# ScalarE instead of VectorE converts the rounded activations of an eight-core feed-forward kernel from int16 back to fp16

### What does this kernel compute?

```python
def bit_linear(x, w):                     # rounded activations, ternary weights
    xq = act_quant(x)                     # round(x * 127/max|x|) * max|x|/127, per row
    wq = weight_quant(w)                  # -1, 0, 1 times a mean
    return einsum('bsd,hd->bsh', xq, wq)

xn = layernorm(x)                         # [16, 2048, 1024]
s = attention(xn)                         # low rank, with decay, out_scale
h = bit_linear(xn, w1)                    # 1024 -> 4096
h = silu(depthwise_conv1d(h, conv_w, conv_b))   # 3 taps along the sequence
g = silu(bit_linear(h, w2))               # 4096 -> 1024
out = x + s * g
```

### Which lines change?

The conversion leaves VectorE's `quant_h`, which keeps the multiplication alone, and becomes `as_float` in ScalarE's program. ScalarE runs it in the same step (7 to 14), after the convolution's center, the SiLU and the magnitudes of that step and ahead of the step's attention copies; the gates of the next step come behind it. Semaphores keep their counts: `qm` after the multiplication, `hq` after the conversion.

```diff
-        def quant_h(i, k, half):
+        def quant_h(i, k):
             hv = ring[i % 3][:, 4 * k:4 * k + 4, 2:GT + 2]
-            if half == 0:
-                if k == 0:
-                    v.wait_ge(S["rbe"], i + 1)
-                v.tensor_tensor(
-                    out=hv.bitcast(I16), in0=hv,
-                    in1=rb.ap().unsqueeze(1).broadcast_to([128, 4, GT]),
-                    op=ALU.mult).then_inc(S["qm"], 1)
-            else:
-                v.wait_ge(S["qm"], 8 * i + k + 1)
-                v.tensor_copy(out=hv, in_=hv.bitcast(I16)).then_inc(S["hq"], 1)
+            if k == 0:
+                v.wait_ge(S["rbe"], i + 1)
+            v.tensor_tensor(
+                out=hv.bitcast(I16), in0=hv,
+                in1=rb.ap().unsqueeze(1).broadcast_to([128, 4, GT]),
+                op=ALU.mult).then_inc(S["qm"], 1)
...
                 if do_q:
-                    quant_h(i_q, k_q, 0)
+                    quant_h(i_q, k_q)
                 if m in (0, 8) and 0 <= p - 3 < NG:
                     final(p - 3, m // 8, 0)
                 if 0 <= p < NG:
                     evict(p, m)
                 if m in (0, 8) and 0 <= p - 3 < NG:
                     final(p - 3, m // 8, 1)
-                if do_q:
-                    quant_h(i_q, k_q, 1)
...
+        def as_float(i, k):                      # in scalar_program
+            hv = ring[i % 3][:, 4 * k:4 * k + 4, 2:GT + 2]
+            s.wait_ge(S["qm"], 8 * i + k + 1)
+            copy(hv, hv.bitcast(I16)).then_inc(S["hq"], 1)
...
+                i_q = p - 2 if m >= 7 else p - 3     # behind silu and magnitudes
+                if 0 <= i_q < NG and (m - 7) % 16 < 8:
+                    as_float(i_q, (m - 7) % 16)
                 if m == 6 and 0 <= p - 2 < NG:
                     row_out(rb, psH[:, 0:256], "pRB", p - 2, "rbe")
```

### What did one profiled run look like?

The page is one execution under the profiler, slowest core; times in us unless marked ns, Lnnn a source line. Parts: engine busy times, 40 slices in busy tenths (PEclk is TensorE's granted clock), DMA queues, the critical chain, the costliest instruction groups (busy, mean ns, idle before and its releaser), DMA issues.

```text
span 1262.6 us, 24600 instructions; the slowest of 8 cores (1247.1 to 1262.6 us)
## 1 busy us (share of the span) xinstructions
PE 1102.5 (87%) x7994; PEld 767.5 (61%) x7994; DVE 970.9 (77%) x1710; ACT 744.7 (59%) x1209; POOL 132.8 (11%) x382
## 2 busy tenths in 40 slices
PE   0126666579999999999999999999999999999987
PEld 0014455457677776767677767777777776766433
DVE  3766457687878787887979797978787878768873
ACT  1248979856474757465756566565747565544730
POOL 0000602020202011020201020201020100000000
PEclk9998888799999999999999999999999999999999
DMA  8847824501011112111111202020102110101112
GB/s 234 261 167 233 270 107 157 200 18 67 16 54 35 68 35 68 35 68 35 52 51 35 68 34 69 34 69 34 50 20 68 34 35 35 35 35 35 67 40 78
DMA packets 23453, 97.92 MB, mean 78 GB/s; under 512 B 2848, under 2 KB 5536, under 8 KB 17952
## 3 DMA queue, kind: packets, MB, share of 16 engines
q1 hardware_dynamic: 23328, 96.35, 22.8%
HBM read 79.56 MB, written 16.78 MB: 76 GB/s over the span
## 4 chain that ended last, share of the span: by engine, by line
PE 76%; DVE 8%; issue 5%; ACT 5%; DMA 4%; SPq 1%; DVEq 0%; POOL 0%; ACTq 0%; POOLq 0%
PE psE L381 16%; PE psF L381 16%; PE psB L342 15%; PE psA L342 15%; PE psD L367 3%; PE psC L367 3%; DMA sb_raw<-w2r 3%; ACT sb_raw L856 1%; DMA sb_raw<-w1r 1%; DVE sb_bst L569 1%; PE psG L430 1%; PE psG L327 1%; DVE sb_h L725 1%; SPq L243 1%; PE psH L327 1%
## 5 line engine op out<-in xcount | busy, mean ns | idle before, releaser
L381 PE MATMUL psE<-sb_w2q,sb_h 128*128 128x512 fp8e4 x1024 | 389.0, 380 | 13.1 <-DVE sb_h L731 7.1
L381 PE MATMUL psF<-sb_w2q,sb_h 128*128 128x512 fp8e4 x1024 | 389.1, 380 | 0.0
L342 PE MATMUL psB<-sb_xqT,sb_w1q 128*128 128x256 bf16 x2048 | 253.5, 279 | 25.5 <-DVE sb_w1q L547 18.1
L342 PE MATMUL psA<-sb_xqT,sb_w1q 128*128 128x256 bf16 x2048 | 249.1, 276 | 13.0 <-DVE sb_w1q L547 10.7
L342 PEld LDWEIGHTS psB<-sb_xqT,sb_w1q 128*128 128x128 fp8e4 x2048 | 203.6, 100 | 78.2 <-issue 28.2
L342 PEld LDWEIGHTS psA<-sb_xqT,sb_w1q 128*128 128x128 fp8e4 x2048 | 202.0, 99 | 63.1 <-issue 15.1
L381 PEld LDWEIGHTS psE<-sb_w2q,sb_h 128*128 128x128 f16 x1024 | 100.2, 98 | 115.7 <-issue 19.0
L725 DVE TENSOR_TENSOR sb_h<-sb_h,sb_rb 128x1024 int16<-128x1024 f16 x128 | 156.4, 1222 | 9.0 <-ACT sb_rb L856 3.5
L381 PEld LDWEIGHTS psF<-sb_w2q,sb_h 128*128 128x128 f16 x1024 | 100.3, 98 | 98.9 <-issue 0.8
L915 ACT ACTIVATE sb_h<-psD,sb_convb 128x256 f16<-128x256 f32 x144 | 60.2, 469 | 134.0 <-PE psD L367 133.8
L915 ACT ACTIVATE sb_h<-psC,sb_convb 128x256 f16<-128x256 f32 x144 | 60.2, 469 | 131.5 <-PE psC L367 131.0
(11 more groups left out here) (133 smaller groups left out, 1223.2 us busy)
## 6 DMA issues: line engine op xcount, KB each, us to landing
sb_raw<-w2r SPq DMA_DIRECT2D x26, 1024.0 KB, 6.8
sb_xin<-x SPq DMA_DIRECT2D x16, 1024.0 KB, 5.1
sb_raw<-w1r SPq DMA_DIRECT2D x16, 1024.0 KB, 17.3
sb_xres<-x SPq DMA_DIRECT2D x32, 512.0 KB, 4.0
out<-sb_g SPq DMA_DIRECT2D x32, 512.0 KB, 2.9
sb_basis_f<-basis SPq DMA_DIRECT2D x1, 512.0 KB, 8.7
sb_basisT_f<-basisT SPq DMA_DIRECT2D x1, 512.0 KB, 9.0
sb_coef_f<-qc SPq DMA_DIRECT2D x1, 128.0 KB, 3.1
```

The lines of the kernel that those rows point to most:

```text
L342: mm = t.matmul(out=psAB[m % 2][:, cc * 256:(cc + 1) * 256], lhsT=w1q[:, 2 * m + cc, dk, :], rhs=xqT[p % 2][:, dk, :], start=(dk == 0), st ...
L381: mm = t.matmul(out=bank[:, 0:512], lhsT=ring[i % 3][:, c, 2 + tl * 128: 130 + tl * 128], rhs=w2q[:, c, o:o + 512], start=(c == 0), stop=( ...
```

### How fast was the old version?

| what | value |
| --- | --- |
| lowest timed run | 1260.57 us |
| the profiled execution, own time | 1264.15 us |
| its span, slowest core (core 3) | 1262.6 us |
| its spans over the 8 cores | 1247.1 to 1262.6 us |
| TensorE (PE) busy | 1102.5 us, 87% |
| VectorE (DVE) busy | 970.9 us, 77% |
| ScalarE (ACT) busy | 744.7 us, 59% |
| GpSimd (POOL) busy | 132.8 us, 11% |
| conversions int16 to fp16 on VectorE (line 731) | 128, between 412 and 428 ns, median 417 ns |

### Did it help?

Change in run time: +0.94%.

The changed kernel takes 1272.32 us (median of 4 runs, 1271.23 to 1272.67). The ratio to the kernel before is 1.0094, with a 95% interval from 1.0074 to 1.0114: slower by 0.9%, clear of the noise, and within 2%. (The median of the first four runs of the kernel before, 1312.04 us, holds two disturbed ones; the comparison leaves them out, and undisturbed the kernel before takes 1260.57 to 1264.19 us.)

What follows compares the result with a forecast made beforehand. The prediction took TensorE to bound the kernel, so only its waits could move the end. 1264 us, plus 12 (0.9 in each of 13 groups), minus 2 in the drain, gave 1274 us, range 1260 to 1292.

Steps and rivals of the forecast that it cites:

- What bounds the kernel: Middle phase: TensorE busy all 63.00 of 63 us, VectorE 51.80, ScalarE 37.84; time taken off VectorE there buys nothing.
- The step that loses: Step 8, after the first conversion on ScalarE: TensorE's second product waits for emptied banks, about 0.7 us in each group.
- The wait that it named: Two gates on ScalarE, behind the first conversion and two attention copies, end near 738.4 us instead of 737.26.
- ScalarE late in steps 13 to 15: May add some tenths of a microsecond at the last conversions and at the gates of step 0.
- the strong way to a slower kernel: ScalarE's queue falls behind in steps 10 to 15: 2.5 us in each of 13 groups, about 1296 us.
- The sum: Over the groups: 0.9 us lost in each of 13, 12 us, added to 1264 us before the drain's gain.
- The drain: Last phases, VectorE late: of 3.7 us that TensorE waits there for conversions, about 2 us should go.
- The total: Whole kernel: 1274 us, range 1260 to 1292; chances 0.02 faster by over 2%, 0.81 within, 0.17 slower by over 2%.

### Why the prediction came out as it did

Some words first. A phase is 16 steps, in which TensorE works on one group of 256 rows; eleven phases run at a full pace, and the last ones drain the pipeline. In step 8 of a phase ScalarE applies two gates, which empty the two banks of TensorE's second product.

**What bounds the kernel.** The prediction said that TensorE is full in the middle phases, so that time taken off VectorE buys nothing there. Right: VectorE's 0.42 us conversions left it eight times in each phase, and every one of the eleven phases became longer, 67.71 us on average against 66.82. (An old wait did go in one: in the phase of the kernel before that starts at 528.39 us TensorE had waited 0.30 us in step 9 for a conversion on VectorE.)

**The step that loses.** The prediction put the loss in step 8 and gave 0.7 us for each group: ScalarE waits for the first multiplication, converts, and only then comes to the attention copies and the gates, so that TensorE's second product waits for its banks. Right, and this is the main cause: with this one conversion on ScalarE and the other seven on VectorE the kernel took 1271.27 us, within 1.1 us of the full change (1272.32), and with the other seven on ScalarE and this one on VectorE it took 1263.44, 0.1% above the kernel before. Step 8 lost 0.59 to 1.29 us in a group, 0.77 us on average. In the one full phase in which the multiplication was done early, the twelfth, the same conversion cost nothing.

**The wait that it named.** The prediction priced the gates, as the last thing that the second product needs, and had their end about 1.1 us later than before. Right: counted from the first matmul of step 8, the second gate ended 2.69 us after it and not 1.63 in the phase looked at, 1.06 us later; 0.40 us of that was slack, and 0.66 us was lost. (The prediction's own times, 738.4 and 737.80 us, give 0.6; the 0.14 us from the gate's end to the product's start makes up its 0.7.) In all 33 phases of the three kernels that have the first conversion on ScalarE the second product starts 0.14 or 0.15 us after the second gate ends. The prediction did not see another wait, which ends earlier: VectorE's attention mask needs the two copies that stand behind the conversion, and TensorE's product ahead of the gated one needs the mask. TensorE waited for it in each of the eleven phases, but by itself it would have cost 0.46 us in the phase looked at, and the gates' 0.66 us covers it. With the conversion placed behind the copies the wait for the mask was gone and the gates came 0.42 us earlier, the time of the copies; they still cost 0.24 us in the phase looked at, and the kernel took 1269.6 us.

**ScalarE late in steps 13 to 15.** "Some tenths of a microsecond" were forecast, there and at the gates of step 0. It is 0.16 us in a phase, in step 15, where the eighth conversion reaches TensorE late, and nothing in step 0; the run with only the other seven on ScalarE shows it alone, as 66.98 us against 66.82. The load itself, 47.70 us of ScalarE's time in a phase and not 40.55 (7.1 us more, where 8.5 was estimated), cost nothing more there: the strong way to a slower kernel, a queue that falls behind in several steps, did not happen.

**The sum.** 0.9 us in each of 13 groups, 12 us, was forecast. The trace has 0.89 us in each of 11 and none in the next, 9.8 us: the size was right, and the count two too many. The phase that began at 1071.15 us took 64.38 us in both kernels: VectorE has no statistics of a further group to make there, so the multiplication starts 3 us earlier and ScalarE does not wait for it. The phase behind it already belongs to the drain.

**The drain.** The prediction gave back 2 us, since TensorE waits there for VectorE's conversions. This is the step that failed: from the end of the twelfth phase to the last matmul that carries the attention's result it is 128.49 us before (1127.45 to 1255.94) and 128.40 after (1135.53 to 1263.93), so 0.1 us came back. TensorE's waits for VectorE's conversions there, 3.7 us in all, became waits for ScalarE's:

```profile
PE psE L381 <- ACT sb_h L850: 2.0, 3, 0.8
```

ScalarE's busy time in the 40 us phase of the drain rose from 22.43 to 29.67 us. Its queue has the conversion, the center of the convolution, the SiLU and the magnitudes of the last groups back to back (from 1194 to 1215 us it hardly pauses), so it was the late engine in VectorE's place: the stretch of the second product that waits for these conversions took 18.86 us (1194.62 to 1213.48) where it had taken 19.02 (1186.18 to 1205.20). The first conversion of the last group won 0.57 us, and two other waits took the gain back: 0.28 us at the gates just ahead of it (1.46 us of wait, 1.18 before) and 0.35 us at a group's row maxima (0.56 us, 0.21 before). With the first conversion back on VectorE the drain was 0.7 us shorter than before. What the prediction had wrong is that VectorE's wait would go without ScalarE's taking its place.

**The total.** 1274 us was forecast with a range of 1260 to 1292, and "slightly slower but within 2%"; 1272.32 us was measured, 0.9% slower. Two errors, of 2 us each, one in the count of the groups (12 us forecast, 9.8 measured) and one in the drain (2 us back forecast, 0.1 measured), cancel out in it, and that is luck.

### What carries over to other kernels?

An operation moved to an engine with time to spare costs what stands behind it in that engine's queue, not its own duration times its count: here one of eight moved conversions made nearly all of the loss, since its input was not ready when its turn came and it kept two 0.3 us copies and two gates waiting. Where that input was done 3 us earlier, the same conversion cost nothing. Look, for each moved instruction, at what comes next in the queue and who waits for that, through every engine until the one that bounds the kernel. Where several waits ahead of one instruction end close together, price the one that ends last, since it covers the others. Before calling an engine's load the cause, move the part with the tight neighbours and the part with the load apart; two runs did it here.

### What did the runs show of the hardware?

A wait of TensorE can be longer than the idle time that the profile shows. A matmul of 512 columns is shown busy for 0.38 us, but the next one starts 0.22 us after it, so the first 0.16 us of a wait lie under the matmul ahead. With the conversion behind the copies TensorE is busy for 67.11 of 67.24 us, 0.13 us idle, and yet the phase is 0.45 us longer than the 66.79 us of the same phase before:

```profile
733.32:800.56 67.24, 67.11 (x502) 47.09 (x500) 53.01 (x96) 47.62 (x79) 8.91 (x23) 1.00 0.14 48
```

In that run the list of TensorE's waits has the gates of step 8 for three of the eleven phases only, the longest ones. The distance from the start of one instruction to its start in the next group showed such waits to 0.01 us where the busy time did not.
